# Own slot tables for the head of layer two's first pair, earlier scatters and expert blocks, and y of layer two summed on GpSimd

## What was changed

- Layer two: GpSimd adds all 16 products of a channel tile in `product[:, m, :]`, and VectorE reads y there; the identity matmuls are gone. The bank that they used takes the up product of every second slot from slot 6 on.
- Layer one: in the second pair GpSimd adds two products each before TensorE takes them. The 16 scatters are issued in slots 0 to 3 instead of 0 to 15, the blocks begin ten slots earlier, the first two gathers ten and seven.
- The head of layer two's first pair has one table for each engine and four PSUM banks, and the first two gate products of layer two are issued in the last slots of layer one.
- The DRAM rows are laid out so that B and C of a state are adjacent, and their broadcast copies each row pair as one run of 2T elements; the wait for the stored rows is made ahead of the first load that reads them.

```diff
-HEAD1 = {6: "stat1", 7: "var1", 9: "xn", 11: "xnT", 12: "logits", 13: "lmax", 14: "lexp xi0 xs0",
-         16: "row0", 17: "soft1 xi1 xs1", 19: "soft2", 20: "soft3", 21: "cwT", 22: "dt0", 23: "z0 sz0 rest0",
-         24: "row1 less0", 25: "z1 sz1", 26: "dt1", 27: "rest1", 28: "less1", 29: "ln xr", 30: "del0", 31: "dec0"}
+PE10 = {4: "xnT", 7: "logits xi0", 8: "xi1", 9: "z0", 10: "z1", 13: "row0", 14: "row1", 16: "dt0", 17: "dt1", 18: "cwT"}
+ACT10 = {3: "xn", 5: "xnT", 9: "lexp", 11: "xs0 xs1 sz0 sz1", 14: "row0", 15: "row1", 17: "dt0", 18: "dt1", 19: "cwT", 20: "hand",
+         22: "ln", 28: "xr", 29: "dec0"}
+DVE10 = {0: "stat1", 1: "var1", 2: "xn", 8: "lmax", 11: "soft1", 12: "soft2", 13: "soft3", 19: "rest0", 20: "rest1",
+         22: "low", 25: "del0"}
+POOL10 = {1: "var1", 20: "less0", 21: "less1"}
+BANK_OF10 = dict(xnT=7, logits=7, xi0=2, xi1=3, z0=1, z1=7, row0=2, row1=3, dt0=1, dt1=7, cwT=2)
...
+FIRST_GATES = [125, 127]
...
-SUM_LAG0, SUM_LAG1 = 3, 4
+SUM_LAG1 = 4
+GROUP_OF = [2 if i in (1,) else 1 for i in range(PAIRS)]
+GROUPS0 = [list(range(N * i + k, N * i + k + GROUP_OF[i])) for i in range(PAIRS) for k in range(0, N, GROUP_OF[i])]
+GROUP0 = {g: n for n, group in enumerate(GROUPS0) for g in group}
+SUM0_AT = [CH0[group[-1]] + (3 if len(group) == 1 else 4) for group in GROUPS0]
...
-PAIR = 4
-ENTRIES = C1 // PAIR
-SUMS1 = [max(CHUNKS1[PAIR * e + PAIR - 1] + SUM_LAG1, LATE + 1) for e in range(ENTRIES)]
...
-SCATTER_AT = list(range(NT))
-UP_AT = [22 + 4 * b for b in range(BLOCKS)]
+SCATTER_AT = [k // 4 for k in range(NT)]
+UP_AT = [12 + 4 * b for b in range(BLOCKS)]
...
-GATHER_AT = [86, 91, 95, 112]
-TANH_AT = [91, 95, 99, 116]
-GATE_AT = [92, 96, 109, 118]
-GATED_AT = [92, 96, 109]
+GATHER_AT = [76, 84, 92, 112]
+TANH_AT = [81, 89, 98, 117]
+GATE_AT = [83, 91, 101, 119]
+GATED_AT = [84, 92, 109]
...
+def up_bank(u):
+
+    return Y_BANK if u >= LATE and u % 2 == 0 else UP_BANK
+
+
+def up_before(u):
+
+    earlier = [k for k in range(u) if up_bank(k) == up_bank(u)]
+    return earlier[-1] if earlier else None
...
-                src = crow[(g // N) % 2, 0:1, :, g % N, :]
-                sp.dma_start(cb_pair(g), src.to_broadcast((128, 2, T))).then_inc(cb0_in[CB_OF[g]].sem, 16)
+                src = crow[(g // N) % 2, 0, g % N:g % N + 1, :, :].rearrange("n k t -> n (k t)")
+                sp.dma_start(cb_pair(g).rearrange("p k t -> p (k t)"), src.to_broadcast((128, 2 * T))).then_inc(cb0_in[CB_OF[g]].sem, 16)
...
                 for k, at in enumerate((0, 64)):
-                    sp.dma_start(crow[j % 2, m, k, 0:count, :], rows[at:at + count, m, :]).then_inc(rows_out.sem, 16)
-                if layer == 1:
-                    sp.wait_ge(rows_out.sem, rows_out.at1(j, 32 * (m + 1)))
...
-                v.tensor_tensor(hid[:, u % 2, :], sg[:, PLACE[u], :], bank[UP_BANK][:, :], ALU.mult).then_inc(hid_ready.sem, 1)
+                v.tensor_tensor(hid[:, u % 2, :], sg[:, PLACE[u], :], bank[up_bank(u)][:, :], ALU.mult).then_inc(hid_ready.sem, 1)
...
-                dve.wait_ge(summed.sem, summed.at1(i, (m + 1) * N // PAIR))
+                dve.wait_ge(group_ready.sem, group_ready.at1(i, m + 1))
                 dve.wait_ge(kept_ready.sem, kept_ready.at1(i, 1))
-                v.tensor_tensor(yT[:, m, :], xd[:, m, :], bank[Y_BANK][:, :], ALU.add).then_inc(yT_ready.sem, 1)
+                v.tensor_tensor(yT[:, m, :], xd[:, m, :], product[:, m, :], ALU.add).then_inc(yT_ready.sem, 1)
...
-            def multiply1(at, c):
-
+            def multiply1(i, c):
+
+                at = in1(i)
+                m, k = divmod(c, N)
                 pool.wait_ge(state_ready.sem, at(state_ready, c + 1))
                 pool.wait_ge(cb_in[c % ROWS].sem, at(cb_in[c % ROWS], 32 * (c // ROWS + 1)))
-                e = c // PAIR
                 cs = CB[:, c % ROWS, 0, :]
-                if c % PAIR == 0:
-
-                    pool.wait_ge(summed.sem, at(summed, max(e - PRODS + 1, 0)))
-                    p.tensor_tensor(product[:, e % PRODS, :], state[:, c % RING, :], cs, ALU.mult).then_inc(state_used.sem, 1)
+                if k == 0:
+
+                    if i == 0:
+                        pool.wait_ge(summed.sem, summed.at0(0, len(GROUPS0)))
+                    else:
+                        pool.wait_ge(yT_ready.sem, yT_ready.at1(i - 1, m + 1))
+                    p.tensor_tensor(product[:, m, :], state[:, c % RING, :], cs, ALU.mult).then_inc(state_used.sem, 1)
                 else:
 
-                    pool.wait_ge(group_ready.sem, at(group_ready, e))
+                    pool.wait_ge(group_ready.sem, at(group_ready, m))
                     p.tensor_tensor(addend, state[:, c % RING, :], cs, ALU.mult).then_inc(state_used.sem, 1)
                     pool.wait_ge(state_used.sem, at(state_used, c + 1))
-                    ins = p.tensor_tensor(product[:, e % PRODS, :], product[:, e % PRODS, :], addend, ALU.add)
-                    if c % PAIR == PAIR - 1:
+                    ins = p.tensor_tensor(product[:, m, :], product[:, m, :], addend, ALU.add)
+                    if k == N - 1:
                         ins.then_inc(group_ready.sem, 1)
                     else:
                         step(ins)
...
-                if g >= RING_Y:
-                    pool.wait_ge(summed.sem, summed.at0(0, g - RING_Y + 1))
-                p.tensor_tensor(product[:, g % RING_Y, :], state[:, g % RING, :], cb_pair(g)[:, 0, :], ALU.mult).then_inc(state_used.sem, 1)
+                n = GROUP0[g]
+                cs = cb_pair(g)[:, 0, :]
+                here = product[:, PRODUCT_OF[n], :]
+                if g == GROUPS0[n][0]:
+                    if product_before(n, PRODUCT_OF[n]):
+                        pool.wait_ge(summed.sem, summed.at0(0, product_before(n, PRODUCT_OF[n])))
+                    if len(GROUPS0[n]) > 1 and product_before(n, PRODS):
+                        pool.wait_ge(summed.sem, summed.at0(0, product_before(n, PRODS)))
+                    if PRODUCT_OF[n] == PRODS and added(n):
+                        pool.wait_ge(product_ready.sem, product_ready.at0(0, added(n)))
+                    p.tensor_tensor(here, state[:, g % RING, :], cs, ALU.mult).then_inc(state_used.sem, 1)
+                else:
+                    if added(n - 1):
+                        pool.wait_ge(product_ready.sem, product_ready.at0(0, added(n - 1)))
+                    p.tensor_tensor(addend, state[:, g % RING, :], cs, ALU.mult).then_inc(state_used.sem, 1)
+                    pool.wait_ge(state_used.sem, state_used.at0(0, g + 1))
+                    ins = p.tensor_tensor(here, here, addend, ALU.add)
+                    if g == GROUPS0[n][-1]:
+                        ins.then_inc(product_ready.sem, 1)
+                    else:
+                        step(ins)
...
-            def sum_entry(i, e):
-                if e == 0:
-
-                    pe.wait_ge(s_read.sem, s_read.at1(i, 0))
-                    pe.wait_ge(gated.sem, gated.at1(i, 0))
-                if e == N // PAIR:
-                    pe.wait_ge(yT_ready.sem, yT_ready.at1(i, 1))
-                pe.wait_ge(group_ready.sem, group_ready.at1(i, e + 1))
-                k = e % (N // PAIR)
-                t.matmul(bank[Y_BANK][:, :], ident[:, :], product[:, e % PRODS, :], start=(k == 0), stop=(k == N // PAIR - 1)).then_inc(summed.sem, 1)
-
-            def sum_product(g):
-                i, c = divmod(g, N)
+            def sum_product(n):
+                group = GROUPS0[n]
+                i, c = divmod(group[0], N)
                 if c == 0:
 
                     pe.wait_ge(yT_ready.sem, yT_ready.at0(i, 0))
-                pe.wait_ge(state_used.sem, state_used.at0(0, g + 1))
-                t.matmul(bank[Y_BANK][:, :], ident[:, :], product[:, g % RING_Y, :], start=(c == 0), stop=(c == N - 1)).then_inc(summed.sem, 1)
+                if len(group) == 1:
+                    pe.wait_ge(state_used.sem, state_used.at0(0, group[0] + 1))
+                else:
+                    pe.wait_ge(product_ready.sem, product_ready.at0(0, added(n)))
+                t.matmul(bank[Y_BANK][:, :], ident[:, :], product[:, PRODUCT_OF[n], :], start=(c == 0), stop=(group[-1] % N == N - 1)).then_inc(summed.sem, 1)
...
-                pe.wait_ge(hid_ready.sem, hid_ready.at1(i, u))
-                t.matmul(bank[UP_BANK][:, :], wu[:, e, 128 * f:128 * f + 128], xw[:, e % 2, :], start=True, stop=True).then_inc(up_ps.sem, 1)
+                if up_before(u) is None:
+                    pe.wait_ge(hid_ready.sem, hid_ready.at1(i, 0))
+                else:
+                    pe.wait_ge(hid_ready.sem, hid_ready.at1(i, up_before(u) + 1))
+                if u == LATE:
+                    pe.wait_ge(s_read.sem, s_read.at1(i, 0))
+                    pe.wait_ge(gated.sem, gated.at1(i, 0))
+                t.matmul(bank[up_bank(u)][:, :], wu[:, e, 128 * f:128 * f + 128], xw[:, e % 2, :], start=True, stop=True).then_inc(up_ps.sem, 1)
```

(102 more changed lines are left out.)

45 lines of the change are left out of this document (23 added, 22 removed).

## The computation

```python
# layer one, mamba: d = 128, 16 states
h = exp(delta * A[n]) * h + delta * B[n] * gate     # for each token, state n
y = sum over n of h * C[n]                          # then + x, layernorm, @ W_out
# layer one, experts: each token goes to the one expert of the highest router score
f = (relu(xn @ W1[e] + b1[e]) @ W2[e] + b2[e]) * gate_e
# layer two, mamba: 256 inner channels in 4 heads, 16 states
s = s * exp(delta * A) + delta * u * B ;  y = sum over n of s * C
y = (y + u * Dskip) * silu(z) ; out = y @ W_out
# layer two, experts: every token goes to all eight, weighted by cw
f = sum over e of cw[e] * ((silu(xn @ Wg[e]) * (xn @ Wu[e])) @ Wd[e])
```

## Where the time went without the edit

| | before |
|---|---|
| time, median of three (lowest, highest) | 777.18 us (770.21, 777.67) |
| time of the profiled execution | 772.59 us |
| its span | 770.8 us |
| TensorE busy | 626.0 us, 81% |
| VectorE busy | 564.1 us, 73% |
| GpSimd busy | 513.7 us, 67% |
| ScalarE busy | 461.3 us, 60% |
| DMA packets | 95,792, of them under 2 KB 37,089 |

### Profiler output for the unedited kernel

One profiled execution on the slowest core, in us unless ns is written; L12 is line 12 of the kernel. 1 busy time (PEld: TensorE's weight loads), 2 busy tenths in 40 slices (PEclk: granted clock), 3 DMA queues, 4 the chain that ended last, 5 costly groups with the idle time before them and its releaser, 6 DMA issues. The chain is left out here.

```text
span 770.8 us, 8087 instructions
## 1 busy us (share of the span) xinstructions
PE 626.0 (81%) x1974; PEld 330.0 (43%) x1974; DVE 564.1 (73%) x899; ACT 461.3 (60%) x724; POOL 513.7 (67%) x419
## 2 busy tenths in 40 slices
PE   4455699899445874899989799997899998989995
PEld 2211476677112423454434445443554443535442
DVE  6577567758658845977777977676888677888983
ACT  6834375665523457856676755776584768575650
POOL 3378346445467634777776796787688686799983
PEclk9557799999856895999999999999999999999999
DMA  8376887897687626686656597665486675498960
GB/s 251 92 204 184 260 276 247 321 311 231 175 249 217 185 60 160 174 206 167 158 145 169 140 221 179 151 151 156 135 187 177 159 192 148 127 218 212 208 165 14
DMA packets 95792, 142.24 MB, mean 185 GB/s; under 512 B 8353, under 2 KB 37089, under 8 KB 95745
## 3 DMA queue, kind: packets, MB, share of 16 engines
q1 hardware_dynamic: 92560, 130.74, 64.1%
q0 software_dynamic: 3184, 10.98, 3.9%
HBM read 133.23 MB, written 8.45 MB: 184 GB/s over the span
## 5 line engine op out<-in xcount | busy, mean ns | idle before, releaser
L832 DVE TENSOR_TENSOR_SCAN state<-decay,bank 128x512 f32<-128x512 f32 x128 | 155.9, 1218 | 8.2 <-issue 0.4
L1776 PE MATMUL bank<-xw,wu 128*128 128x512 f32 x256 | 139.8, 628 | 27.1 <-DVE hid L946 26.7
L1136 POOL TENSOR_TENSOR product<-state,CB 128x512 f32<-128x512 f32 x96 | 123.1, 1282 | 52.1 <-DVE state L832 49.4
L946 DVE TENSOR_TENSOR hid<-sg,bank 128x512 f32<-128x512 f32 x128 | 85.9, 671 | 69.9 <-PE bank L1776 66.7
L1459 ACT ACTIVATE sg<-bank 128x512 f32<-128x512 f32 x128 | 75.3, 597 | 102.3 <-PE bank L1687 88.8
L1786 PE MATMUL bank<-hid,wd 128*128 128x512 f32 x256 | 133.1, 602 | 0.0
L1138 POOL TENSOR_TENSOR product<-product 128x512 f32<-128x512 f32 x96 | 124.3, 1295 | 7.5
L1706 PE MATMUL bank<-product,early 128*128 128x512 f32 x128 | 83.4, 749 | 46.7 <-POOL product L1150 46.7
L825 DVE TENSOR_TENSOR bank<-bank,CB 128x512 f32<-128x512 f32 x128 | 88.7, 693 | 12.8 <-DMA CB<-crow 11.7
L1776 PEld LDWEIGHTS bank<-xw,wu 128*128 128x128 f32 x256 | 43.8, 192 | 108.8 <-issue 59.5
L1396 ACT ACTIVATE decay<-delta,negA 128x510 f32<-128x510 f32 x128 | 82.1, 709 | 2.2 <-DVE delta L798 1.8
(11 more groups left out here) (215 smaller groups left out, 1009.7 us busy)
## 6 DMA issues: line engine op xcount, KB each, us to landing
CB<-crow SPq DMA_DIRECT2D x256, 256.0 KB, 5.0
CB<-crow SPq DMA_DIRECT2D x44, 512.0 KB, 6.4
cwb<-cwrow SPq DMA_DIRECT2D x32, 256.0 KB, 5.5
szm<-crow SPq DMA_DIRECT2D x11, 512.0 KB, 7.3
cwb<-crow SPq DMA_DIRECT2D x9, 512.0 KB, 7.1
xw<-Wg_dram SPq DMA_DIRECT2D x8, 256.0 KB, 7.6
wu<-Wu_dram SPq DMA_DIRECT2D x8, 256.0 KB, 7.3
wd<-Wd_dram SPq DMA_DIRECT2D x8, 256.0 KB, 7.5
```

Of the source, the lines that this page charges most:

```text
L832: v.tensor_tensor_scan(state[:, c % RING, :], decay[:, PLACE[c], :], drive, 0.0, ALU.mult, ALU.add).then_inc(state_ready.sem, 1)
L946: v.tensor_tensor(hid[:, u % 2, :], sg[:, PLACE[u], :], bank[UP_BANK][:, :], ALU.mult).then_inc(hid_ready.sem, 1)
L1136: p.tensor_tensor(addend, state[:, c % RING, :], cs, ALU.mult).then_inc(state_used.sem, 1)
L1776: t.matmul(bank[UP_BANK][:, :], wu[:, e, 128 * f:128 * f + 128], xw[:, e % 2, :], start=True, stop=True).then_inc(up_ps.sem, 1)
```

## A guess before measuring

The prediction took TensorE to set layer two's pace, with GpSimd pacing the scans after the change, and a 25 us hole before that layer. Savings of 17 + 2 + 12 = 31 us took 777 to 746 us, range 728 to 766.

## Measured

New time over old: 0.9556, so faster.

| | before | after |
|---|---|---|
| time, median (lowest, highest) | 776.51 us (770.21, 777.67), 4 runs | 741.72 us (738.89, 743.85), 4 runs |
| ratio, 95% interval | | 0.9556 [0.9498, 0.9614] |
| time of the profiled execution, its span | 772.59, 770.8 us | 741.59, 739.8 us |
| TensorE busy | 626.0 us, 81% | 582.1 us, 79% |
| VectorE busy | 564.1 us, 73% | 584.2 us, 79% |

A forecast was written before the change was run, and what follows sets the result against it.

The forecast's parts named there:

- The rows: B and C rows, layer two: wider packets bring perhaps 2 us of the 8.3 us of VectorE's waits.
- Layer two's sums: Layer two: 64 identity matmuls (34 us) leave TensorE, GpSimd gets 24 additions (31 us); 17 us counted as saved.
- Layer one's schedule: Layer one: earlier scatters, blocks and gathers and a head over more banks close about half the 25 us hole, 12 us.
- the hole: Last scan of layer one to first of layer two: 25 us, TensorE and VectorE busy little more than half the time.
- The sums in twos of layer one's second pair: Layer one: halving one pair's identity products costs GpSimd eight additions, 10 us, and frees TensorE; nothing net counted.
- The way to the other side: Both layers: GpSimd becomes the bound, all 41 us of additions land against 31 saved, 787 us; chance of slower 0.05.

## Looking back

### Why the prediction was right, and where its terms were not

The forecast was 746 us, and 741.7 us were measured, from 776.5 before. The direction was right and the sum close; the sizes of its terms were not, and their errors nearly cancelled.

**The main cause.** No single part makes the 35 us; three do, and the one that the prediction made smallest is the largest of those that were tried by themselves. Laying the B and C rows side by side in DRAM, so that a partition's copy is one run of 4 KB instead of two of 2 KB, took the kernel before from 778.1 to 761.2 us by itself, 16.9 us, and taken out of the changed kernel it cost 9.1 us (750.8 against 741.7). The sums of layer two off TensorE, with the second bank for its up products, were worth 11.1 us (752.9 us with both put back). The new schedule of layer one is the rest: with the old rows in the changed kernel, layer two's first scan still came at 292.9 us instead of 301.3, 8.4 us earlier. Put together over the profiled spans: 6.0 + 4.4 us for the rows, 8.4 for layer one's schedule, 9.1 for layer two's scans by the sums; with 2.6 us at the end, which also come with the sums, that is 30.5 of the 31.0 us. The rows are worth more alone than beside the rest, and the traces show one reason: the early blocks by themselves, which took the kernel before to 771.4 us, already end most of VectorE's waits for rows in layer one (5.4 to 0.8 us).

**The rows, counted as 2 us.** This is the term that was mis-sized: it measured 9.1 us taken out and 16.9 us put in alone. The prediction took 2 us out of the 8.3 that VectorE waited for rows in 300 us of layer two. Over the whole kernel VectorE waited 17.1 us for rows, 5.4 of them in layer one, and with only the layout changed 10.2 of these went. The rest of the gain, in layer one, was never in the sum: VectorE waited 4.6 us less for ScalarE, ScalarE 5.3 us less for the tokens that TensorE turns for it, and TensorE's own waits for the blocks' tokens fell from 12.4 to 6.6 us. That the cheaper rows bring the tokens sooner is read from the traces, not isolated. From the kernel before to the changed one VectorE's waits for rows in layer two even rise, from 11.7 to 15.8 us. That hides two effects: the layout takes about 4 off (19.7 us with the old rows in the changed kernel), and GpSimd's 24 extra additions put 7 on (8.6 us with them left out). The Trainium skill, page "DMA: Bandwidth & Descriptors", section "Why a DMA increments its semaphore by 16 and not by 1", says that a descriptor moves one contiguous run of the last dimension. The trace agrees: 256 loads of 64 partitions and 64 loads of 128 partitions each lose one run of two, 24,576 in all, and the packets fell by 24,577.

**Layer two's sums, counted as 17 us of 34 after GpSimd's 31 us of additions.** The mechanism was right, the size too large: 11.1 us stayed, of which the second bank holds perhaps 5 (746.9 us without it, in ranges of times that overlap). With the 24 extra additions left out, so that y lacks twelve of its sixteen states, the kernel took 731.2 us: 10.5 of their 31 us were on the path. They reach it through the rows. A row's buffer is loaded anew only behind GpSimd's product with it, and VectorE's waits for rows in layer two were 15.8 us with the additions and 8.6 without. In the last 70 us GpSimd runs products and additions back to back, one every 1.35 us, and sets the pace; over all of layer two's scans it and TensorE are equally busy, 379 of 437 us each.

**Layer one's schedule, counted as half of the hole, 12 us.** The hole between the last scan of layer one and the first of layer two did shrink by 11.0 us, from 25.1 to 14.1. But the last scan of layer one began at 278.9 us in the changed kernel with the old rows, 2.7 later than before, so the net of the schedule is 8.4; profiles of the same layer one differ by up to 2.6 us in these starts. The early scatters and blocks alone, in the kernel before, left the hole at 24.8 us and gave 3.3 us at layer two's first scan. What closes the hole is the new place of the head, by subtraction and by the traces, not by a run of its own. Before, the second softplus of the head began at 288.5 us, 12 us behind the start of layer one's last scan, and VectorE waited 6.9 us for it; in the changed kernel it began at 261.7, 11 us ahead of that scan. The prediction also read the hole too full: VectorE was busy 10.2 of its 26 us, not a little more than half. The sums in twos of layer one's second pair, counted as nothing, were not tried alone.

**The way to the other side: GpSimd becomes the bound, and the time ends at 787 us.** Half of that came: GpSimd sets the end of layer two, but two thirds of its additions there still found idle time.

**What was luck.** The three terms were 17, 2 and 12 us, and over the profiled spans they are 11.7, 10.4 and 8.4. Two were too large by 9 us together and one too small by 8. That the sum came within 5 us of the measured time is owed to that as well as to the mechanism.

### What to carry to other kernels

Price a cheaper DMA over the whole kernel: add up its readers' waits in every stage, and look at the other streams of the same queue where the DMA share is high (0.89 here). When work moves to an engine that is 67% busy, expect part of it on the path, and measure that by leaving the added work out. Follow what that engine frees: here its lateness came back as another engine's wait for a DMA. A sum that comes out right does not show that its terms are: undo the parts one by one.

### What the runs showed of the hardware

The gain from runs of 2 KB to runs of 4 KB was not expected. At equal bytes (142.2 MB) the median landing of the 256 KB loads of the rows went from 5.0 to 4.2 us with only the layout changed, of the 512 KB ones from 6.4 to 5.1 us. The packets of the hardware queue took 64.1% of 770.8 us before, 494 us of each DMA engine, and 61.7% of 756.3 us, 467 us, with the layout alone. In the changed kernel the same step was smaller: 62.7% of 749.5 us against 62.5% of 739.8, 470 against 462 us, and the three other kernels with the long runs and the new schedule lie between 454 and 463; so no fixed price of a packet follows. The Trainium skill, page "DMA: Bandwidth & Descriptors", section Specifications, gives 512 B as the smallest transfer for line rate; both layouts are above it, and here 4 KB still beat 2 KB.
